# Self-attention's output projection in float32r high and low parts, on one Trainium2 core

## The chip, the cores and the metric

The kernel runs on one core of one Trainium2 chip. The metric is the time of one execution on the device, in microseconds; the profile's span runs from the first to the last instruction. TensorE (PE) multiplies, with its weight loads (PEld) recorded apart; VectorE (DVE), ScalarE (ACT) and GpSimd (POOL) do the rest, SyncE (SP) issues transfers. The engines run their own instruction streams in order and meet at semaphores.

## The reference, cut to what matters

One transformer block over x of 64 sequences of 64 rows and 256 features, with a context of 256 rows per sequence:

```python
x = x + xattn(layernorm(x), ctx, ctx, Wq, bq, Wk, bk, Wv, bv, Wo, bo)   # 16 heads of 16
x = x + attn(layernorm(x), w_qkv, b_qkv, w_out, b_out)                  # causal, 16 heads
x = x + ffn(layernorm(x), w_gate, w_up, w_down)                         # quantized to 8 bits

# inside attn:
y = einsum('bhqk,bhkd->bhqd', softmax(att), v)
return y.reshape(B, T, C) @ w_out + b_out
```

The change touches the last line alone: the product of y (256 features) with w_out (256 x 256).

## The kernel before, in words

Two sequences make a tile of 128 rows; there are NT = 32 tiles. The kernel goes through three stages in turn, each over all tiles: cross-attention (to about 565 us), self-attention (to about 770 us) and the feed-forward part. x stays in SBUF as `x_all`.

Nothing plans the work: the order on each engine is written out by hand, one function per engine, and every operation waits for counts of semaphores (`wait_ge`). Several wide products are done in split form: a float32 operand is rounded to a float32r part "h" by a ScalarE copy, the rest "l" is a subtraction on GpSimd, and TensorE adds three products, h·h, h·l and l·h. The projections to q, k and v of both attentions are done so (L297, L312, L665, L684). The output projection of self-attention is not: `pe_out2` (L745) takes the float32 tile `oT2` and `wout_sb`, two products over the two halves of 128 features.

One tile t of self-attention on TensorE (`body2`, L1222) is: scores of tile t + 1 (L696, L703); turning of the probabilities of t (L714); projection to q or k of a later pair (L665); turning of the spread inverse sums of t (L726); output projection of t - 1 (L750); projection to v of t + 2 (L684); turning of the normalized x of t + 5 (L656); product of probabilities and values of t (L739). Tiles 0 to 3 and 24 to 31 are written out, 4 to 23 run in a hardware loop, with semaphore counts computed from the loop's index. The output projection's result shares a PSUM bank with the turned x, so the turning waits for VectorE to have added the projection to `x_all` (`dve_y2`, L782).

VectorE's tile t (`body2`, L1413): `oT2` of t - 1, which is the product with the values times the turned inverse sums (`dve_o2`, L776); maximum and subtraction for the scores of t + 1 (L758, L763); layernorm statistics of t + 6 (L391 to L398); the residual sum `dve_y2` of t - 1; the sums of the exponentials and their inverse (L768, L772); normalized x (L403); v with its bias (L791).

ScalarE's tile t (`body2`, L1537): four copies that lay out v (L826); two copies of the turned probabilities (L844); exponentials of t + 1 (L838); the turned inverse sums (L834); q or k with bias (L808, L816); xnT and its rounded part xh (L796, L800). In the last three tiles the inverse sums come ahead of the exponentials, and in tile 30 the copy of the first quantized x of the feed-forward part (`act_xqt`, L1012) does too.

GpSimd's tile t (`body2`, L1660): spreads the inverse sums of t (`pool_rm2`, L866); block-diagonal keys of t + 2 (`pool_kbd4`, L858); rstd of t + 6 (L511); xl, the low part of xn of t + 5 (L851); the bias of the projection onto `x_all` (L873).

Weights of self-attention arrive during cross-attention. Its q, k, v weights are split there in three pieces of 128x512 (`act_w2h`, L594, `pool_w2l`, L598), one in each of the ScalarE tiles 22 to 24 and of the GpSimd tiles 23 to 25.

At the end of self-attention the stages overlap: TensorE's tiles 30 and 31 are written out (L1257 to L1281) with the first products of the feed-forward part between theirs, and VectorE does layernorm and quantization of the first tiles for that part.

Of the kernel before, what the change touches and what calls it, by code (L numbers as in the profile page):

```python
# [19 lines left out]
F32 = mybir.dt.float32  # L20
# [6 lines left out]
P = 128  # L27
L = 64
S = 256
D = 256  # L30
# [14 lines left out]
def block_kernel(nc, x, ctx_t, wq, bq, wk, bk, wv, bv, wo, bo, w_qkv, b_qk, b_v2, w_out, b_out,  # L45
# [8 lines left out]
    with ctx:  # L54
        def sb(name, shape, dt=F32):
            return ctx.enter_context(nc.sbuf_tensor(name, shape, dt))

        def sem(name):
            return ctx.enter_context(nc.semaphore(name))
# [30 lines left out]
        bqk_sb = sb("bqk_sb", [P, 2 * KT])  # L90
        bv2_sb = sb("bv2_sb", [P, D])
        wout_sb = sb("wout_sb", [P, KT, D])
        bout_sb = sb("bout_sb", [P, D])
        x_all = sb("x_all", [P, NT, D])

# [26 lines left out]
        r_sb = sb("r_sb", [P, KT, 2, L])  # L122
        o_prod = sb("o_prod", [P, KT, 2, L])
        oT = sb("oT", [P, KT, P])

# [110 lines left out]
        pv_mm = sem("pv_mm")  # L238
        op_done = sem("op_done")
        o_ev = sem("o_ev")  # L240
        y_mm = sem("y_mm")
        y_ev = sem("y_ev")

# [349 lines left out]

        def act_w2h(a, i):  # L594
            a.wait_ge(w2_in, 16 * len(SET2))
            nc.scalar.activation(w2h_p[:, i, :], wqkv_p[:, i, :], ACT.Copy).then_inc(w2h_split, 1)

        def pool_w2l(p, i):  # L598
            p.wait_ge(w2h_split, i + 1)
            nc.gpsimd.tensor_tensor(w2l_p[:, i, :], wqkv_p[:, i, :], w2h_p[:, i, :].bitcast(F32),  # L600
                                    ALU.subtract).then_inc(w2l_split, 1)

        b_set = sem("b_set")
        stats2 = sem("stats2")
# [138 lines left out]
            last.then_inc(pv2_mm, 1)  # L743

        def pe_out2(pe, t, turned=None):  # L745
            pe.wait_ge(o2_ev, t + 1)
            pe.wait_ge(y2_ev, t)
            pe.wait_ge(xh_done, t + 6 if turned is None else turned)
            for k in range(KT):
                last = nc.tensor.matmul(y2_ps, oT2[:, k, :], wout_sb[:, k, :],  # L750
                                        start=k == 0, stop=k == KT - 1)
            last.then_inc(y2_mm, 1)

        both = s_both.rearrange("p (a b) -> p a b", b=L)
# [21 lines left out]
        def dve_o2(v, t):  # L776
            v.wait_ge(pv2_mm, t + 1)
            v.wait_ge(r2_ev, t + 1)
            v.wait_ge(y2_mm, t)
            nc.vector.tensor_tensor(oT2[:], o2_ps, r2_sb, ALU.mult).then_inc(o2_ev, 1)  # L780

        def dve_y2(v, t):  # L782
# [36 lines left out]
        def act_v2(a, t, par):  # L819
# [4 lines left out]
            for i in range(2):  # L824
                for hh in range(2):
# [2 lines left out]
                        v2b[par][half(i), :].rearrange("p (j h e) -> p j h e", h=2, e=E)[:, :, hh, :],  # L828
                        ACT.Copy).then_inc(v2_ev, 1)

        def act_r2(a, t):
            a.wait_ge(r2_mm, t + 1)
            a.wait_ge(o2_ev, t)
            nc.scalar.activation(r2_sb, r2_ps, ACT.Copy).then_inc(r2_ev, 1)  # L834
# [19 lines left out]
        def pool_kbd4(p, t, n, s, j):  # L854
            p.wait_ge(kk_ev, n * 2 + 2)
            if not isinstance(t, int) or t > 1:
                p.wait_ge(s2_mm, t - 1)
            nc.gpsimd.tensor_tensor(  # L858
                kbd4[j][:], kT2[s][:, :, j * P:(j + 1) * P].unsqueeze(2).to_broadcast([P, KT, 4, P]),
                qm4_sb[:].unsqueeze(1).unsqueeze(3).to_broadcast([P, KT, 4, P]),  # L860
                ALU.mult).then_inc(kbd4_pool, 1)

        def pool_rm2(p, t):
            p.wait_ge(inv2_done, t + 1)
# [225 lines left out]
        with nc.Block() as block:  # L1090
# [43 lines left out]
            def _(pe):  # L1134
# [61 lines left out]
                pe_pv(pe, t, 0, False)  # L1196
                pe_xt2(pe, 1, x0_ps)
                pe_r(pe, t, 0)
                pe.wait_ge(w2l_split, 3)
                pe.wait_ge(qb_done, 2 * NT)  # L1200
                pe_k2(pe, 0, 0)
                pe_v2(pe, 0, 0, 0)
# [262 lines left out]
            def _(a):  # L1465
# [38 lines left out]
                    body(n * 2, n, 0)  # L1504
                    body(n * 2 + 1, n, 1)
                for i in range(4):
                    body(22 + i, 11 + i // 2, i % 2, w2=i if i < 3 else None)
                with a.Fori(13, NT // 2 - 1) as n:
                    body(n * 2, n, 0)
                    body(n * 2 + 1, n, 1)  # L1510
# [26 lines left out]
                def body2(t):  # L1537


                    early = t >= NT - 3  # L1540
                    act_v2(a, t, t % 2)
                    act_pt2(a, t)
                    if early:
                        act_r2(a, t)
                    if t == NT - 2:
                        act_xqt(a, 0)
                    if t + 1 < NT:
                        act_exp2(a, t + 1)
                    if not early:
                        act_r2(a, t)  # L1550
                    if t + 3 < NT:
                        n = (t + 3) // 2
                        if t % 2:
                            act_k2(a, n, n % 2)
                        else:
                            act_q2(a, n, n % 2)
                    if t + 5 < NT:
                        act_xt2(a, t + 5, (t + 5) // 2 % 2, (t + 5) % 2, xq_ps)
# [33 lines left out]
            @block.gpsimd  # L1592
            def _(p):
                p.wait_ge(const_set, 1)
                pool_rstd(p, LN1, 0)
                pool_c(p, 0, 0)
                pool_rstd(p, LN1, 1)
                pool_xl1(p, 0, 0)
                pool_xl1(p, 1, 1)
                pool_c(p, 0, 1)  # L1600
                p.wait_ge(w1_in, 16 * len(SET1))
                for j in range(2):
                    pool_xb(p, j, 0, j)

                def body(t, n, j, w2=None, ahead2=True):

                    if ahead2:
                        pool_rstd(p, LN1, t + 2)
                    pool_rm(p, t, 0)
                    if ahead2:  # L1610
                        pool_xb(p, t + 2, n + 1, j)
                    if j == 0:
                        pool_c(p, t + 1, 0)
                    if ahead2:
                        pool_xl1(p, t + 2, j)
                    if j == 1:
                        pool_c(p, t + 1, 0)
                    pool_rm(p, t, 1)
                    pool_c(p, t + 1, 1)
                    if w2 is not None:  # L1620
                        pool_w2l(p, w2)

                body(0, 0, 0)
                body(1, 0, 1)
                with p.Fori(1, 11) as n:
                    body(n * 2, n, 0)
                    body(n * 2 + 1, n, 1)
                body(22, 11, 0)
                for i in range(3):
                    body(23 + i, (23 + i) // 2, (23 + i) % 2, i)  # L1630
                with p.Fori(13, NT // 2 - 1) as n:
                    body(n * 2, n, 0)
                    body(n * 2 + 1, n, 1)
                body(NT - 2, NT // 2 - 1, 0, ahead2=False)


                t = NT - 1
                pool_rstd(p, LN2, 0)
                pool_rm(p, t, 0)
                pool_rstd(p, LN2, 1)  # L1640
                pool_xl(p, 0, 0, 0)
                pool_rstd(p, LN2, 2)
                pool_xl(p, 1, 0, 1)
                p.wait_ge(wq_step, 36)
                pool_kbd4(p, 0, 0, 0, 0)
                pool_rstd(p, LN2, 3)
                pool_rm(p, t, 1)
                pool_kbd4(p, 1, 0, 0, 1)
                pool_xl(p, 2, 1, 0)
                pool_rstd(p, LN2, 4)  # L1650
                pool_xl(p, 3, 1, 1)
                for i in range(4):
                    pool_xb2(p, i)
                pool_rstd(p, LN2, 5)
                pool_xb2(p, 4)
                pool_xl(p, 4, 0, 0)
                pool_xb2(p, 5)
                p.wait_ge(r_mm, 2 * NT)

                def body2(t):  # L1660
                    pool_rm2(p, t)
                    if t + 2 < NT:
                        n = (t + 2) // 2
                        pool_kbd4(p, t + 2, n, n % 2, t % 2)
                    if t == NT - 5:
                        pool_rstd3(p, 0)
                    if t + 6 < NT:
                        pool_rstd(p, LN2, t + 6)
                    if t + 5 < NT:
                        pool_xl(p, t + 5, (t + 5) // 2 % 2, (t + 5) % 2)  # L1670
                    if t + 6 < NT:
                        pool_xb2(p, t + 6)

                for t in range(NT - 3):
                    body2(t)
                pool_fgu(p, 0, 0)
                pool_rstd3(p, 1)
                body2(NT - 3)
                body2(NT - 2)
                pool_fgu(p, 1, 1)  # L1680
                body2(NT - 1)
                pool_shift3(p, 2)

                def body(t, par):
                    pool_fd_h(p, t, par)
                    if t + 2 < NT:
                        pool_fgu(p, t + 2, par)
                    if t + 3 < NT:
                        pool_shift3(p, t + 3)
                    if t > 0:  # L1690
                        pool_fin(p, t - 1, 1 - par)

                for t in range(NT):
                    body(t, t % 2)
                pool_fin(p, NT - 1, 1)
# [40 lines left out]
```

## Time and profile before

| | |
|---|---|
| median of 3 runs | 913.46 us (912.77 to 914.16) |
| profiled execution | 913.29 us, span 911.5 us |
| PE busy | 875.0 us (96%) |
| PEld busy | 732.8 us (80%) |
| DVE busy | 758.0 us (83%) |
| ACT busy | 695.5 us (76%) |
| POOL busy | 431.4 us (47%) |
| granted TensorE clock, mean | 0.997 |
| L750, output projection: matmuls | 128, 33.1 us |

Busy times are of single engines and overlap. A matmul is pipelined: its recorded duration is longer than the distance to the next one, so the cost of a group is read from the distance of its start to that of the next group, or from the chain of waits, and not from the sum of durations. "Idle" in brackets is the time that the engine stood still before an operation, with what released it.

### The profile page before, as it was taken

Reading aid. Unit: us, or ns where it says so; the run is one execution under the profiler, and the core shown is the slowest. Engines: PE = TensorE matmul, PEld = TensorE weight load, DVE = VectorE, ACT = ScalarE, POOL = GpSimd, SP = SyncE. Lnnn points to the kernel's source line nnn. Section 1 sums busy time; section 2 is a strip of 40 time slices with the busy share of each in tenths; the row PEclk is TensorE's granted clock in tenths of the full one; section 3 lists DMA queues with packets and bytes.
Section 4 is the critical chain, followed back from the end, with each engine's and each line's share of the span. In section 5 each row is a group of like instructions: output and inputs, shape, how many; then the busy total and the mean of one; then the engine's idle time right before and its main releaser. Section 6 shows DMA issues by size and latency. Waiting matters only on the chain.

```text
span 911.5 us, 28303 instructions
## 1 busy us (share of the span) xinstructions
PE 875.0 (96%) x9650; PEld 732.8 (80%) x9666; DVE 758.0 (83%) x1587; ACT 695.5 (76%) x2046; POOL 431.4 (47%) x643
## 2 busy tenths in 40 slices
PE   6999999999999999999999997999999998999997
PEld 5888888888988888888889886888787886666664
DVE  5878878888888888877877876988888888999995
ACT  4777887776776777777777765777777778899996
POOL 3333333333233333333433327676666653677775
PEclk9999999999999999999999999999999999999999
DMA  6222111111110111111111100000000000001001
GB/s 183 96 88 82 41 46 30 42 49 29 41 46 29 41 46 39 31 46 41 32 43 40 35 2 1 3 2 0 1 0 0 0 3 2 23 31 36 29 33 37
DMA packets 31637, 31.86 MB, mean 35 GB/s; under 512 B 3280, under 2 KB 30800, under 8 KB 31568
## 3 DMA queue, kind: packets, MB, share of 16 engines
q1 hardware_dynamic: 30448, 30.47, 11.0%
q10 hardware_dynamic: 1120, 0.59, 0.2%
q8 instruction: 28, 0.46, 0.2%
q14 instruction: 41, 0.34, 0.1%
HBM read 26.86 MB, written 4.19 MB: 34 GB/s over the span
## 4 chain that ended last, share of the span: by engine, by line
PE 78%; ACT 12%; issue 4%; DVE 4%; DMA 0%; POOL 0%; ACTq 0%; DVEq 0%; SPq 0%; POOLq 0%
PE psum L342 11%; PE psum L297 9%; PE psum L329 9%; PE psum L312 9%; PE psum L368 6%; PE psum L665 5%; ACT probs L1017 4%; PE psum L703 3%; PE psum L714 3%; PE psum L377 3%; PE psum L284 3%; PE psum L750 3%; ACT probs L503 3%; PE psum L684 2%; PE psum L350 2%
## 5 line engine op out<-in xcount | busy, mean ns | idle before, releaser
L503 ACT ACTIVATE probs<-psum,nmax 128x256 f32<-128x256 f32 x512 | 237.3, 487 | 63.3 <-DVE nmax L460 62.4
L460 DVE TENSOR_REDUCE nmax<-psum 128x2 f32<-128x512 f32 x256 | 158.9, 683 | 24.3 <-PE psum L329 23.6
L511 POOL TENSOR_TENSOR rstd<-vare,minus_half 128x1 f32<-128x1 f32 x96 | 53.1, 553 | 153.8 <-DVE vare L398 151.3
L342 PE MATMUL psum<-id_sb,probs 128*128 128x128 f32 x1024 | 124.6, 273 | 0.5 <-ACT probs L503 0.5
L527 POOL TENSOR_TENSOR cl<-c_sb,ch 128x512 fp32r<-128x512 f32 x64 | 81.6, 1274 | 78.8 <-ACT ch L478 78.8
L342 PEld LDWEIGHTS psum<-id_sb,probs 128*128 128x128 f32 x1024 | 112.9, 140 | 3.4 <-ACT probs L503 2.8
L484 ACT ACTIVATE probsT<-psum 128x512 f32<-128x512 f32 x160 | 89.4, 603 | 30.7 <-PE psum L342 30.5
L503 ACT ACTIVATION_READ_ACCUMULATOR probs<-psum,nmax 128x1 f32 x512 | 112.6, 220 | 0.0
L534 POOL TENSOR_TENSOR rm<-rinv,hm_sb 128x256 f32<-128x256 f32 x64 | 39.7, 620 | 120.7 <-DVE rinv L437 120.7
L329 PE MATMUL psum<-k_sb,qb 32*128 32x256 f32 x1024 | 88.8, 401 | 3.8 <-DVE k_sb L413 1.8
L329 PEld LDWEIGHTS psum<-k_sb,qb 32*128 32x128 f32 x1024 | 62.1, 184 | 15.4 <-issue 10.8
L368 PE MATMUL psum<-probsT,v_sb 128*32 128x128 f32 x2048 | 69.2, 276 | 0.0
L368 PEld LDWEIGHTS psum<-probsT,v_sb 128*32 128x32 f32 x2048 | 52.0, 109 | 21.1 <-issue 20.7
L430 DVE COPY probsT<-psum 128x512 f32<-128x512 f32 x96 | 63.2, 658 | 0.3
L858 POOL TENSOR_TENSOR w_all<-c_sb,qm_sb 128x1024 f32<-128x1024 f32 x32 | 60.6, 1893 | 3.0 <-ACT c_sb L808 3.0
L444 DVE TENSOR_TENSOR o_prod<-psum,r_sb 128x256 f32<-128x256 f32 x64 | 27.0, 422 | 40.9 <-issue 34.9
L312 PE MATMUL psum<-wvh,ch 128*128 128x256 f32 x256 | 60.2, 317 | 0.0
L297 PE MATMUL psum<-ch,wkh 128*128 128x256 f32 x256 | 56.9, 304 | 2.2 <-DVE wkl L1310 1.6
L838 ACT ACTIVATE w_all<-w_all 128x1024 f32<-128x1024 f32 x32 | 33.9, 1058 | 27.4 <-DVE w_all L763 27.4
L408 DVE TENSOR_TENSOR v_sb<-psum,bv_sb 128x512 f32<-128x512 f32 x64 | 43.9, 686 | 11.9 <-PE psum L312 11.8
L297 PE MATMUL psum<-cl,wkh 128*128 128x256 f32 x256 | 51.7, 283 | 0.0
L297 PE MATMUL psum<-ch,wkl 128*128 128x256 f32 x256 | 51.3, 282 | 0.0
(141 smaller groups left out, 2334.9 us busy)
## 6 DMA issues: line engine op xcount, KB each, us to landing
c_sb<-in_ctx_t SPq DMA_DIRECT2D x64, 256.0 KB, 2.7
x_sb<-in_x SPq DMA_DIRECT2D x32, 128.0 KB, 2.4
out<-y_sb SPq DMA_DIRECT2D x32, 128.0 KB, 1.7
w_all<-in_w_gate SPq DMA_DIRECT2D x1, 1024.0 KB, 6.5
w_all<-in_w_up SPq DMA_DIRECT2D x1, 1024.0 KB, 5.7
w_all<-in_w_down SPq DMA_DIRECT2D x1, 1024.0 KB, 5.8
wqkv_sb<-in_w_qkv SPq DMA_DIRECT2D x1, 768.0 KB, 5.7
wk_sb<-in_wk ACTq DMA_DIRECT2D x1, 256.0 KB, 3.9
```

The source lines that it names most:

```text
L297: last = nc.tensor.matmul(k_ps[:, m, :], w[:, k, cols], c[s][:, k, :], start=n + k == 0, stop=n == 2 and k == KT - 1)
L312: last = nc.tensor.matmul(v_ps[:, kh, :], c[s][:, k, keys], w[:, k, :], start=n + k == 0, stop=n == 2 and k == KT - 1)
L329: last = nc.tensor.matmul(sp[c][:, m * S:(m + 1) * S], qb[m][rows, 2 * j + s, :, :].rearrange("p h q -> p (h q)"), k_sb[rows, m, :], start ...
L342: last = nc.tensor.transpose(sp[g][:, c:c + P], probs[:, 2 * g + u, kh * P:(kh + 1) * P], id_sb[:])
L368: last = nc.tensor.matmul(op[32 * c:32 * c + 32, m * P:(m + 1) * P], v_sb[s][:, kh, 32 * j:32 * j + 32], probsT[:, 2 * c + m, kh, :], star ...
L430: nc.vector.tensor_copy(probsT[:, 2 * g:2 * g + 2, :, :].rearrange("p a b c -> p (a b c)"), sp[g]).then_inc(pt_dve, 1)
L460: nc.vector.tensor_reduce(nmax[:, 2 * g:2 * g + 2], sp[g].rearrange("p (u s) -> p u s", u=2), AX.X, ALU.max, negate=True).then_inc(max_don ...
L484: nc.scalar.activation(probsT[:, 2 * g:2 * g + 2, :, :].rearrange("p a b c -> p (a b c)"), sp[g], ACT.Copy).then_inc(pt_act, 1)
L503: nc.scalar.activation(probs[:, j, :], sp[g][:, u * S:(u + 1) * S], ACT.Exp, bias=nmax[:, j:j + 1], accum_out=rsum[:, j:j + 1]).then_inc(e ...
L511: nc.gpsimd.tensor_tensor(rstd[:], vare[:], minus_half[:], ALU.pow).then_inc(ln.rstd_done, 1)
L527: nc.gpsimd.tensor_tensor(cl[s][:], c_sb[s][:], ch[s][:].bitcast(F32), ALU.subtract).then_inc(cl_done, 1)
L858: nc.gpsimd.tensor_tensor(kbd4[j][:], kT2[s][:, :, j * P:(j + 1) * P].unsqueeze(2).to_broadcast([P, KT, 4, P]), qm4_sb[:].unsqueeze(1).uns ...
```

## The change

The output projection of tiles 0 to 29 is done in split form. `w_out` is split once, as a fourth piece of `act_w2h` and `pool_w2l` (ScalarE tile 25, GpSimd tile 26; GpSimd's loop over cross-attention tiles starts two tiles later for it, tiles 26 and 27 being written out). In every tile ScalarE copies `oT2` to `oh`, rounded to float32r (`act_oh2`, behind the v copies and ahead of the copies of the turned probabilities), and GpSimd subtracts (`pool_ol2`, behind the spreading of the inverse sums and ahead of the block-diagonal keys). `pe_out2` waits for that and issues six float32r matmuls of 128x256. Tiles 30 and 31 stay in float32. `dve_o2`, which overwrites `oT2`, waits for the low part of the tile before and not for its projection, except in the last tile.

```diff
         def act_w2h(a, i):
             a.wait_ge(w2_in, 16 * len(SET2))
-            nc.scalar.activation(w2h_p[:, i, :], wqkv_p[:, i, :], ACT.Copy).then_inc(w2h_split, 1)
+            if i < 3:
+                nc.scalar.activation(w2h_p[:, i, :], wqkv_p[:, i, :], ACT.Copy).then_inc(w2h_split, 1)
+            else:
+                nc.scalar.activation(w2oh[:], wout_sb[:], ACT.Copy).then_inc(w2h_split, 1)
...
+                nc.gpsimd.tensor_tensor(w2ol[:], wout_sb[:], w2oh[:].bitcast(F32),
+                                        ALU.subtract).then_inc(w2l_split, 1)
...
         def pe_out2(pe, t, turned=None):
-            pe.wait_ge(o2_ev, t + 1)
             pe.wait_ge(y2_ev, t)
             pe.wait_ge(xh_done, t + 6 if turned is None else turned)
-            for k in range(KT):
-                last = nc.tensor.matmul(y2_ps, oT2[:, k, :], wout_sb[:, k, :],
-                                        start=k == 0, stop=k == KT - 1)
+            if isinstance(t, int) and t >= NT - 2:
+                pe.wait_ge(o2_ev, t + 1)
+                for k in range(KT):
+                    last = nc.tensor.matmul(y2_ps, oT2[:, k, :], wout_sb[:, k, :],
+                                            start=k == 0, stop=k == KT - 1)
+                last.then_inc(y2_mm, 1)
+                return
+            pe.wait_ge(ol2_done, t + 1)
+            for n, (o, w) in enumerate(((oh, w2oh), (oh, w2ol), (ol, w2oh))):
+                for k in range(KT):
+                    last = nc.tensor.matmul(y2_ps, o[:, k, :], w[:, k, :],
+                                            start=n + k == 0, stop=n == 2 and k == KT - 1)
             last.then_inc(y2_mm, 1)
...
         def dve_o2(v, t):
             v.wait_ge(pv2_mm, t + 1)
             v.wait_ge(r2_ev, t + 1)
-            v.wait_ge(y2_mm, t)
+            if t < NT - 1:
+                v.wait_ge(ol2_done, t)
+            else:
+                v.wait_ge(y2_mm, t)
...
+        def act_oh2(a, t):
+            a.wait_ge(o2_ev, t + 1)
+            a.wait_ge(y2_mm, t)
+            nc.scalar.activation(oh[:], oT2[:], ACT.Copy).then_inc(oh2_done, 1)
...
+        def pool_ol2(p, t):
+            p.wait_ge(oh2_done, t + 1)
+            nc.gpsimd.tensor_tensor(ol[:], oT2[:], oh[:].bitcast(F32), ALU.subtract)\
+              .then_inc(ol2_done, 1)
...
                     act_v2(a, t, t % 2)
+                    if 0 < t < NT - 1:
+                        act_oh2(a, t - 1)
                     act_pt2(a, t)
...
                     pool_rm2(p, t)
+                    if 0 < t < NT - 1:
+                        pool_ol2(p, t - 1)
                     if t + 2 < NT:
```

## Rows read from the trace of the kernel before

**Rows 1.** One stretch: its us; busy us of PE, PEld, DVE, ACT, POOL; TensorE clock

```profile
600.00:620.00 20.00, 19.82 (x253) 15.88 (x253) 17.48 (x34) 15.11 (x36) 13.50 (x17) 1.00 0.00 1
```

**Rows 2.** Chain of waits: start, us on the chain, what

```profile
576.74 0.87 PE psum L750 x4
...
662.23 0.86 PE psum L750 x4
663.10 0.71 PE psum L684 x6
...
753.89 0.88 PE psum L750 x4
...
767.10 0.49 ACT xq L1006
```

**Rows 3.** Timeline of ScalarE, one tile: start, us, operation, [idle before]

```profile
664.52 0.38 ACT L800 ACTIVATE ch<-psum 128x256 fp32r<-128x256 f32 x1
664.92 1.31 ACT L826 ACTIVATE v<-v2b 64x128 f32<-64x128 f32 x4
666.76 0.60 ACT L844 ACTIVATE probsT<-psum 128x512 f32<-128x512 f32 x1 [0.53 <-PE psum L714]
```

**Rows 4.** Timeline of GpSimd, the same tile

```profile
660.47 1.90 POOL L858 TENSOR_TENSOR w_all<-c_sb,qm_sb 128x1024 f32<-128x1024 f32 x1
663.00 0.55 POOL L511 TENSOR_TENSOR rstd<-vare,minus_half 128x1 f32<-128x1 f32 x1 [0.64 <-DVE vare L398]
665.05 0.75 POOL L851 TENSOR_TENSOR cl<-xnT,ch 128x256 fp32r<-128x256 f32 x1 [1.50 <-ACT ch L800]
...
666.45 0.62 POOL L866 TENSOR_TENSOR rm<-rinv,ones 128x256 f32<-128x256 f32 x1
```

**Rows 5.** Timeline of VectorE, the same tile

```profile
662.77 0.15 DVE L398 TENSOR_SCALAR vare<-mv 128x1 f32<-128x1 f32 x1
663.13 0.42 DVE L785 TENSOR_TENSOR x_all<-psum,x_all 128x256 f32<-128x256 f32 x1 [0.21 <-PE psum L750]
...
665.46 0.41 DVE L780 TENSOR_TENSOR oT<-psum,r_sb 128x256 f32<-128x256 f32 x1
```

**Rows 6.** Groups by line and shape: busy us, mean ns of one, idle before

```profile
L527 POOL TENSOR_TENSOR cl<-c_sb,ch 128x512 fp32r<-128x512 f32 x64 | 81.6, 1274 | 78.8 <-ACT ch L478 78.8
L478 ACT ACTIVATE ch<-c_sb 128x512 fp32r<-128x512 f32 x64 | 40.7, 637 | 0.0
L826 ACT ACTIVATE v<-v2b 64x128 f32<-64x128 f32 x128 | 39.4, 308 | 3.0 <-PE psum L739 0.3
```

**Rows 7.** Timeline of TensorE, the same tile

```profile
662.07 1.03 PE L750 MATMUL psum<-wout_sb,oT 128*128 128x256 f32 x4
662.75 0.59 PE L684 MATMUL psum<-w2h,ch 128*128 128x256 f32 x2
...
663.80 0.41 PE L656 MATMUL psum<-id_sb,xn 128*128 128x128 f32 x2
664.14 0.65 PE L739 MATMUL psum<-probsT,v 128*32 128x64 f32 x32
```

**Rows 8.** Timelines of the handover, tiles 29 to 31, engines as named

```profile
763.19 0.62 POOL L866 TENSOR_TENSOR rm<-rinv,ones 128x256 f32<-128x256 f32 x1 [3.15 <-DVE rinv L772]
763.30 0.41 DVE L780 TENSOR_TENSOR oT<-psum,r_sb 128x256 f32<-128x256 f32 x1
764.14 1.03 PE L750 MATMUL psum<-wout_sb,oT 128*128 128x256 f32 x4
765.00 0.38 PE L1038 MATMUL psum<-id_sb,xq 128*128 128x128 f32 x2
765.42 0.38 ACT L1012 ACTIVATE xqT<-psum 128x256 bf16<-128x256 f32 x1 [0.70 <-PE psum L1038]
766.13 1.06 ACT L838 ACTIVATE w_all<-w_all 128x1024 f32<-128x1024 f32 x1 [0.33 <-DVE w_all L763]
```

**Rows 9.** Timeline of ScalarE in cross-attention, where a weight piece would stand

```profile
445.32 0.47 ACT L503 ACTIVATE probs<-psum,nmax 128x256 f32<-128x256 f32 x1 [0.67 <-DVE nmax L460]
```

More of the change, by code:

```diff
@@ L92, in block_kernel @@
         wout_sb = sb("wout_sb", [P, KT, D])
+        w2oh, w2ol = sb("w2oh", [P, KT, D], F32R), sb("w2ol", [P, KT, D], F32R)
         bout_sb = sb("bout_sb", [P, D])
@@ L124, in block_kernel @@
         oT = sb("oT", [P, KT, P])
+        oh, ol = sb("oh", [P, KT, P], F32R), sb("ol", [P, KT, P], F32R)
         qT2 = [sb(f"qT2{s}", [P, KT, 2 * P]) for s in range(2)]
@@ L240, in block_kernel @@
         o_ev = sem("o_ev")
+        oh2_done = sem("oh2_done")
+        ol2_done = sem("ol2_done")
         y_mm = sem("y_mm")
@@ L595, in act_w2h @@
             a.wait_ge(w2_in, 16 * len(SET2))
-            nc.scalar.activation(w2h_p[:, i, :], wqkv_p[:, i, :], ACT.Copy).then_inc(w2h_split, 1)
+            if i < 3:
+                nc.scalar.activation(w2h_p[:, i, :], wqkv_p[:, i, :], ACT.Copy).then_inc(w2h_split, 1)
+            else:
+                nc.scalar.activation(w2oh[:], wout_sb[:], ACT.Copy).then_inc(w2h_split, 1)
         def pool_w2l(p, i):
             p.wait_ge(w2h_split, i + 1)
-            nc.gpsimd.tensor_tensor(w2l_p[:, i, :], wqkv_p[:, i, :], w2h_p[:, i, :].bitcast(F32),
-                                    ALU.subtract).then_inc(w2l_split, 1)
+            if i < 3:
+                nc.gpsimd.tensor_tensor(w2l_p[:, i, :], wqkv_p[:, i, :], w2h_p[:, i, :].bitcast(F32),
+                                        ALU.subtract).then_inc(w2l_split, 1)
+            else:
+                nc.gpsimd.tensor_tensor(w2ol[:], wout_sb[:], w2oh[:].bitcast(F32),
+                                        ALU.subtract).then_inc(w2l_split, 1)
         b_set = sem("b_set")
@@ L778, in dve_o2 @@
             v.wait_ge(r2_ev, t + 1)
-            v.wait_ge(y2_mm, t)
+            if t < NT - 1:
+                v.wait_ge(ol2_done, t)
+            else:
+                v.wait_ge(y2_mm, t)
             nc.vector.tensor_tensor(oT2[:], o2_ps, r2_sb, ALU.mult).then_inc(o2_ev, 1)
@@ L1198, in _ @@
                 pe_r(pe, t, 0)
-                pe.wait_ge(w2l_split, 3)
+                pe.wait_ge(w2l_split, 4)
                 pe.wait_ge(qb_done, 2 * NT)
@@ L1506, in _ @@
                 for i in range(4):
-                    body(22 + i, 11 + i // 2, i % 2, w2=i if i < 3 else None)
+                    body(22 + i, 11 + i // 2, i % 2, w2=i)
                 with a.Fori(13, NT // 2 - 1) as n:
@@ L1628, in _ @@
                 body(22, 11, 0)
-                for i in range(3):
+                for i in range(4):
                     body(23 + i, (23 + i) // 2, (23 + i) % 2, i)
-                with p.Fori(13, NT // 2 - 1) as n:
+                body(27, 13, 1)
+                with p.Fori(14, NT // 2 - 1) as n:
                     body(n * 2, n, 0)
```

## The prediction

> **What bounds the kernel now.** I read the table of engines by stage first, then the chain of waits, then the timeline of each engine through one tile of self-attention, and last the stretch where self-attention hands over to the feed-forward part.
>
> The change lives in self-attention. In a 20 us stretch of it TensorE is busy 19.82 us at the full granted clock (1.00), VectorE 17.48, ScalarE 15.11, GpSimd 13.50 [rows 1]: only TensorE has no room. The chain agrees. From the first output projection on it (576.74) to the last (753.89) it runs through TensorE alone, one projection a tile, 28 of them: tiles 0 to 27, 177.15 us / 27 = 6.56 us apart. Behind the last one the chain changes to VectorE and ScalarE [rows 2]. So a nanosecond of TensorE counts 28 times, and in the last tiles an operation put on ScalarE or GpSimd may count instead.
>
> **What goes and what comes on TensorE.** A projection in float32 is two products, recorded as four matmuls. It takes 0.86 to 0.88 us of the chain [rows 2]: the first starts at 662.07, the first of the value projection behind it is issued at 662.75 while the fourth still runs, and the chain puts the end at 663.10. The new form is three products over two halves, six float32r matmuls of 128x256, which is the very shape of the value projection behind it: six take 0.71 us, 0.118 each [rows 2]. Per tile 0.864 - 0.71 = 0.154 us, and 28 x 0.154 = 4.31 us. Bounds: 0.86 - 0.71 = 0.15 gives 4.2 us, 0.88 - 0.71 = 0.17 gives 4.8.
>
> The Trainium skill, "FP8 and Floating Point Precision", section "TensorE Precision Notes", says that true FP32 makes four passes through the array, so two products are 8 passes against 6 single ones; as an estimate from that page the new form would take 0.864 x 6/8 = 0.65 us and the 28 tiles would give 6.0 us. The measured 0.71 us of the same shape disagrees with that ratio.
>
> **Does the new input come in time?** The old projection waited only for VectorE's oT2. The new one waits for oT2, then ScalarE's rounded copy oh, then GpSimd's difference ol. Behind that wait in TensorE's queue stand the value projection, the turning of the next xn and the product with the values. No row shows the two new operations in this place, so I price them. oh is a copy of 128x256 from SBUF on ScalarE: between 0.31 (a copy of 128 columns) and 0.64 (512 columns) [rows 6]; interpolated, 0.31 + 128/384 x 0.33 = 0.42 us. ol has the form of GpSimd's xl, 128x256 to float32r: 0.75 us [rows 4]; below it the 0.62 of the spreading of the inverse sums [rows 4], above it 1.27 for twice the columns [rows 6].
>
> The steps, in the tile of the rows. oT2 is ready at 665.46 + 0.41 = 665.87 [rows 5]. ScalarE finishes the v2 copies at 664.92 + 1.31 = 666.23 and then sits idle 0.53 us before the copies of the turned probabilities at 666.76 [rows 3]; oh takes 666.23 to 666.65 and fits into that idle time. Without that cover it would push those copies, which TensorE wants only for the product with the values some 4 us later (664.14 + 6.56 = 670.70 [rows 7]). GpSimd spreads the inverse sums first, 666.45 to 667.07 [rows 4], then does ol, 667.07 to 667.82. TensorE wants it at 662.07 + 6.56 = 668.63 [rows 7]: 0.8 us early. With both upper prices it is 666.87 for oh and 667.07 + 1.27 = 668.34 for ol, still in time. So the wait costs nothing in the steady tiles.
>
> What ol delays on GpSimd: the block-diagonal keys (660.47 to 662.37) and all behind them move 0.75 us back. The keys then end at 663.12 and the scores that need them start behind the product with the values, after 664.14. rstd waits for VectorE 0.64 us before 663.00, so it moves only 0.11. GpSimd idles 1.50 us before xl, which doesn't move [rows 4].
>
> What is late next? In the hardware loop TensorE turns xn at 663.80, although the value projection ends at 663.10 + 0.71 = 663.81 by the model of the chain and earlier by its issue times: its queue first waits for VectorE's residual sum, 663.13 + 0.42 = 663.55 [rows 5, 7]. That sum follows the projection, so it has to move forward by the same 0.154 or the gain stays there. VectorE finished its previous operation at 662.77 + 0.15 = 662.92 and idled 0.21 us [rows 5]; the sum can start at 662.98. It fits, with 0.06 us to spare: the thinnest cover in this forecast.
>
> **Costs of nothing.** In cross-attention ScalarE rounds one more 128x512 piece (w_out, 0.64 us as a context copy of that size [rows 6]); it goes in front of exponentials before which ScalarE idles 0.67 us [rows 9], and without that cover it costs at most 0.64 once. GpSimd's piece is 1.3 us once, as the low part of a context tile of that size [rows 6]; it goes to the end of a tile's work there, and the first projection, which wants it, comes at 576.74, with six tiles of cross-attention between. That GpSimd's loop is written out for two tiles more, and four more tiles in SBUF: nothing. VectorE's wait for the low part in place of the projection is released earlier than the old one.
>
> **The handover, where it costs.** Tiles 28 and 29 still use the new form, while the chain has left TensorE. Take tile 29 in the old times. Its oT2 is ready at 763.30 + 0.41 = 763.71; oh lasts to 764.13; the step from ScalarE to GpSimd takes 0.15 (xh ends at 664.90, xl starts at 665.05 [rows 3, 4]), so ol lasts from 764.28 to 765.03; the inverse sums are spread at 763.81 and don't hold it [rows 8]. The old projection started at 764.14, the new one at 765.08, and it ends 0.71 later at 765.79. Behind it TensorE turns the first quantized xq (765.00 before, now 765.83); ScalarE's copy of that follows 0.42 later (765.42, now 766.25) and the last tile's exponentials are queued behind the copy: 766.13 before, released by VectorE, now 766.25 + about 0.33 = 766.58 [rows 8]. That is 0.45 us late, and the next link of the chain, ScalarE's xq at 767.10 [rows 2], stands right behind them in ScalarE's queue. So I charge 0.45 us. With the lower prices (0.31, 0.62) it is 0.45 - 0.11 - 0.13 = 0.21, with the upper (0.64, 1.27) 0.45 + 0.22 + 0.52 = 1.19. Tile 28 is late by about as much, but VectorE, which is on the path there, wants its result only about then: up to 0.1 us. The feed-forward part behind is only moved.
>
> **Sum.** The profiled execution took 913.29 us (span 911.5), 0.17 below the median of 913.46. 913.29 - 4.31 + 0.45 = 909.43; against the median 909.60. I say 909.5. The bounds put it between 913.3 - 4.8 + 0.2 = 908.7 and 913.5 - 4.2 + 1.2 = 910.5.
>
> **Rivals.**
> 1. *VectorE's residual sum takes over the place of the projection.* For: 0.06 us of cover only, and VectorE is busy 17.48 of 20 us. Against: VectorE starts its round when the scores are done, so it moves with TensorE, and it does idle there. It would bite in the 20 tiles of the hardware loop (4 to 23); if the sum can't move at all, 20 x 0.154 = 3.1 us are lost: up to 912.6, half of it 911.1.
> 2. *A ring through GpSimd, slower.* ol frees the projection; 663.13 - 662.07 - 0.154 = 0.91 later the residual sum starts, 0.67 later xn is turned, 1.10 later xh is done on ScalarE, 0.15 to xl, 1.40 to the spreading, 0.62 for it, then the next ol, 0.75: 5.60 us [rows 3 to 5, 7]. The period wanted is 6.41, so the ring is slack by 0.8. It decides from an ol of 1.56 us (gain gone at 1.71). At 1.90, the price of GpSimd's longest operation here [rows 4], the ring is 6.75 and the 28 tiles lose 28 x 0.19 = 5.3 us; with 0.45 + 1.15 at the handover about 920. Against: xl has the same form at 0.75.
> 3. *The gain is the larger one.* A float32r matmul could stream in half the time of one of the projection's four, 0.864/4/2 = 0.108: six take 0.65 us, 28 x 0.216 = 6.0 us are saved, and the time is 913.5 - 6.0 + 0.45 = 907.9. For: the value projection's 0.118 may hold something that comes with its place. Against: that it is the same shape, right behind. (The rule that gives this ratio is the one from "FP8 and Floating Point Precision" of the Trainium skill above.)
> 4. *The float32r parts are in time, but the handover costs its upper price and the first rival costs half*: 911.8. This is the case of no change.
>
> **How the numbers follow.** The forecast 0.70; the first rival alone 0.13 (0.05 of it above 911.6); the ring 0.07 (0.04 slower, 0.03 between); the larger gain 0.05; the fourth and what I don't see 0.05 (0.01 faster, 0.02 same, 0.02 slower). What a measurement can tell from no change is 0.2%, 1.8 us: under 911.6 counts as faster. Faster 0.70 + 0.08 + 0.05 + 0.01 = 0.84, same 0.05 + 0.03 + 0.02 = 0.10, slower 0.06. The range goes from 908.3 (a little under the lower bound) to 911.8 (most of the first rival) and leaves out the larger gain, the far end of the first rival and the ring.
>
> **What would show it.** In the profile after, right: the projection's line shows six matmuls a tile at 0.12 us spacing and 0.71 us on the chain, tiles 6.41 us apart, no idle TensorE time released by GpSimd's ol before tile 28, ScalarE's idle time before the turned probabilities down from 0.53 to about 0.1, VectorE's before the residual sum from 0.21 to about 0.05, and the last exponentials about 0.45 us later than the 12.2 us they now stand behind the last projection on the chain. Wrong: TensorE waiting for ol in the steady tiles (the ring), the turning of xn moving away from the value projection (the first rival), spacing near 0.108 (the third), or a delay of over 1.2 us at the handover.

## The result and the profile after

The changed kernel takes 910.85 us (median of 8 runs, 909.51 to 912.78), the kernel before 914.15 us (8 runs, 912.77 to 915.70): 3.3 us less, ratio 0.9962 with a 95% interval of 0.9952 to 0.9972. The forecast was 909.5, range 908.3 to 911.8, 3.96 us less than the 913.46 it started from; over eight runs the kernel before itself came out 0.69 us higher. One of the six executions of the last version in the table below took 961.14 us at a mean granted clock of 0.85 and is left out of its ratio.

The profiled execution has a span of 907.7 us against 911.5. Tile by tile, by the starts of the product with the values (L739 before, L752 after) and of the last tile's exponentials, from the timelines:

| | before | after | difference |
|---|---|---|---|
| tile 0's product with the values starts | 571.97 | 571.52 | -0.45 |
| tile 27's | 749.24 | 744.69 | -4.55 |
| mean distance of tiles 0 to 27 | 6.565 | 6.414 | -0.151 |
| from tile 27's to the last exponentials | 16.90 | 17.67 | +0.77 |
| from the last exponentials to the end | 145.34 | 145.34 | 0 |

Of the 0.45 us ahead of tile 0, 0.25 are there at the first tile of cross-attention (24.62 against 24.37), before anything of the change could act. The rest is no more than executions differ by: in the traces of the changed kernel and its variants below, which have the same code up to there, tile 0's product starts between 571.52 and 574.25. The change itself gives 177.27 - 173.17 = 4.10 us in the 27 distances, gives 0.77 back behind tile 27's product, and so comes to 3.33; the medians say 3.30.

The output projection of tile 27 stands behind tile 27's product, so its gain lies inside the 0.77. The residual sum that this projection releases divides the two cleanly. It starts 182.82 us after tile 0's product before the change and 178.57 after it: 4.25 us for 28 projections, 0.152 each. From that sum to the last exponentials it takes 11.34 us before and 12.27 after, and these 0.93 us are the handover's own cost.

What answers to [rows 2] in the chain of waits of the changed kernel (start, us on the chain, what):

```profile
659.74 0.70 PE psum L771 x6
660.44 0.72 PE psum L697 x6
661.18 0.41 PE psum L669 x2
```

The projection (L771) has gone from 0.86 to 0.70 us. Its new inputs are in time. ScalarE, GpSimd and TensorE in one tile of the changed kernel, from their timelines (columns as in [rows 3, 4, 7]; L858 is the rounded copy oh, L894 the low part ol, L900 the spreading of the inverse sums, L887 the keys):

```profile
662.30 1.31 ACT L850 ACTIVATE v<-v2b 64x128 f32<-64x128 f32 x4
663.63 0.42 ACT L858 ACTIVATE oh<-oT 128x256 fp32r<-128x256 f32 x1
664.15 1.09 ACT L873 ACTIVATE probsT<-psum 128x512 f32<-128x512 f32 x2
...
662.43 0.73 POOL L880 TENSOR_TENSOR cl<-xnT,ch 128x256 fp32r<-128x256 f32 x1 [1.38 <-ACT ch L824]
...
663.81 0.62 POOL L900 TENSOR_TENSOR rm<-rinv,ones 128x256 f32<-128x256 f32 x1
664.39 0.73 POOL L894 TENSOR_TENSOR ol<-oT,oh 128x256 fp32r<-128x256 f32 x1
665.09 1.89 POOL L887 TENSOR_TENSOR w_all<-c_sb,qm_sb 128x1024 f32<-128x1024 f32 x1
...
665.93 0.48 PE L771 MATMUL psum<-w2oh,oh 128*128 128x256 f32 x2
666.25 0.40 PE L771 MATMUL psum<-w2ol,oh 128*128 128x256 f32 x2
666.48 0.40 PE L771 MATMUL psum<-w2oh,ol 128*128 128x256 f32 x2
```

oh takes 0.42 us and sits in ScalarE's former idle time; the 0.53 us in brackets of [rows 3] are gone and the copies of the turned probabilities begin 0.10 us behind it. ol ends at 664.39 + 0.73 = 665.12, 0.81 us ahead of the projection at 665.93. GpSimd still idles 1.38 us ahead of xl (1.50 in [rows 4]).

### The profile page after: what moved, and what is told of

Read it like the earlier page. It is cut to its first block, busy times and chain, and to the rows that moved or that the text cites. A ratio compares the mean times of both kernels' runs of the same rounds, so it can differ in the third digit from the quotient of the medians.

```text
span 907.7 us, 28492 instructions
## 1 busy us (share of the span) xinstructions
PE 870.0 (96%) x9710; PEld 730.9 (81%) x9726; DVE 757.4 (83%) x1587; ACT 705.2 (78%) x2077; POOL 452.3 (50%) x674
## 4 chain that ended last, share of the span: by engine, by line
PE 78%; ACT 12%; issue 4%; DVE 4%; POOL 1%; DMA 0%; ACTq 0%; DVEq 0%; SPq 0%; POOLq 0%
PE psum L348 11%; PE psum L303 9%; PE psum L335 9%; PE psum L318 9%; PE psum L374 6%; PE psum L678 5%; ACT probs L1051 4%; PE psum L716 3%; PE psum L727 3%; PE psum L383 3%; PE psum L290 3%; ACT probs L509 3%; PE psum L697 2%; PE psum L771 2%; PE psum L356 2%
## 5 line engine op out<-in xcount | busy, mean ns | idle before, releaser
L887 POOL TENSOR_TENSOR w_all<-c_sb,qm_sb 128x1024 f32<-128x1024 f32 x32 | 60.6, 1894 | 3.0 <-ACT c_sb L832 3.0
L867 ACT ACTIVATE w_all<-w_all 128x1024 f32<-128x1024 f32 x32 | 33.9, 1061 | 26.0 <-DVE w_all L784 26.0
```

The costliest lines, as they stand in the source:

```text
L887: nc.gpsimd.tensor_tensor(kbd4[j][:], kT2[s][:, :, j * P:(j + 1) * P].unsqueeze(2).to_broadcast([P, KT, 4, P]), qm4_sb[:].unsqueeze(1).uns ...
```

## The experiments

All are compared by the same three readings: mean distance of tiles 0 to 27, time from tile 27's product with the values to the last exponentials ("handover", the gain of tile 27's projection included), and the time where it was taken often enough. Single executions differ by up to 4 us (913.45 to 917.51 in 23 of the kernel before), so the kernels that ran once are read by their traces.

| kernel | mean distance | handover | time against the kernel before |
|---|---|---|---|
| before | 6.565 | 16.90 | |
| changed | 6.414 | 17.67 | 0.9962 (0.9952 to 0.9972) |
| all added work, product in float32 | 6.571 | 17.72 | one run: 914.63 |
| low part's product left out | 6.296 | 17.55 | one run: 908.13 |
| low part behind the keys | 7.582 | 20.34 | one run: 945.66 |
| rstd first | 6.420 | 17.32 | one run: 910.99 |
| float32 from tile 28 | 6.420 | 17.19 | one run: 912.00 |
| both | 6.416 | 16.77 | 0.9958 (0.9942 to 0.9975) |
| turning behind the values | 6.519 | 18.04 | 0.9999 (0.9989 to 1.0009) |
| both, and turning behind | 6.517 | 16.91 | 0.9978 (0.9968 to 0.9989) |
| both, and loop written out | 6.257 | 16.77 | 0.9906 (0.9892 to 0.9919) |
| before, loop written out | 6.409 | 16.90 | 0.9956 (0.9941 to 0.9972) |

### Is it the matmuls? All the added work, with the product in float32

```diff
-            for n, (o, w) in enumerate(((oh, w2oh), (oh, w2ol), (ol, w2oh))):
-                for k in range(KT):
-                    last = nc.tensor.matmul(y2_ps, o[:, k, :], w[:, k, :], ...
+            for k in range(KT):
+                last = nc.tensor.matmul(y2_ps, oT2[:, k, :], wout_sb[:, k, :], ...
...
-            if t < NT - 1:
-                v.wait_ge(ol2_done, t)
-            else:
-                v.wait_ge(y2_mm, t)
+            v.wait_ge(y2_mm, t)
```

> All of the change stays (the split weights, the rounded copy on ScalarE, the difference on GpSimd, TensorE's wait for it), but the product itself is done in float32 from oT2 as before, with VectorE's old wait. Theory A (the gain is the matmuls' spacing alone; the added work is covered in the steady tiles and costs only at the handover): tiles 6.56 us apart in the hardware loop as before the change (6.41 after it), and from tile 27's product with the values to the last tile's exponentials about 17.7 us as after the change (16.89 before it); so in all about 0.8 us slower than before. Rival B (part of the gain comes from elsewhere: oT2 free earlier, other places of the tiles, other order): tiles under 6.5 us. Rival C (the added work presses on the steady tiles too and eats part of a larger gain): tiles over 6.6 us.

Measured: 6.571 us a tile and a handover of 17.72. Its chain of waits shows the projection at its old size again, and the next one a tile later:

```profile
655.97 0.86 PE psum L770 x4
656.84 0.71 PE psum L697 x6
...
662.54 0.87 PE psum L770 x4
```

So the copy, the subtraction and the later wait cost the steady tiles 0.006 us each and the handover 0.82, and the whole gain per tile, 6.571 - 6.414 = 0.157, is the six matmuls in the place of four. Rivals B and C fall. This run also puts back VectorE's old wait ahead of oT2, so by itself it can't tell the matmuls from an oT2 that is free earlier; the traces do, as VectorE stands idle ahead of oT2 in none of tiles 0 to 26, neither before the change, nor after it, nor here.

### How thin is VectorE's cover? Four matmuls

The product of ol with the high part of w_out is left out; the wait for ol stays.

```diff
-            for n, (o, w) in enumerate(((oh, w2oh), (oh, w2ol), (ol, w2oh))):
+            for n, (o, w) in enumerate(((oh, w2oh), (oh, w2ol))):
...
-                                            start=n + k == 0, stop=n == 2 and k == KT - 1)
+                                            start=n + k == 0, stop=n == 1 and k == KT - 1)
```

> The product of the low part of oT2 with the high part of w_out is left out (TensorE still waits for the low part): four float32r matmuls, 0.47 us in place of 0.71. It tests how thin VectorE's cover before the residual sum is. If that sum now holds the turning of xn (it can't start before the layernorm statistics are done, and 0.05 us or less of idle time is left there): tiles about 6.35 us apart in the loop, 0.06 under the 6.41 after the change, and TensorE idle some 0.2 us more ahead of the turning. If the sum doesn't hold it: 6.41 - 0.24 = 6.17 us.

Measured: 0.24 us of TensorE's work less, 0.118 us a tile gained. In between the two forecasts, and on the side of the first. The timelines show who holds it. First VectorE in the changed kernel (the layernorm's vare, then the residual sum), then VectorE and TensorE with four matmuls (the value projection L697, then the turning L669):

```profile
660.26 0.15 DVE L404 TENSOR_SCALAR vare<-mv 128x1 f32<-128x1 f32 x1
660.48 0.42 DVE L809 TENSOR_TENSOR x_all<-psum,x_all 128x256 f32<-128x256 f32 x1
```

```profile
660.52 0.15 DVE L404 TENSOR_SCALAR vare<-mv 128x1 f32<-128x1 f32 x1
660.60 0.42 DVE L809 TENSOR_TENSOR x_all<-psum,x_all 128x256 f32<-128x256 f32 x1
...
660.78 0.40 PE L697 MATMUL psum<-w2h,cl 128*128 128x256 f32 x2
661.27 0.41 PE L669 MATMUL psum<-id_sb,xn 128*128 128x128 f32 x2
```

After the change the sum starts 0.22 us behind the start of vare, with no idle time of VectorE left in brackets; with four matmuls it starts 0.08 behind it, as early as VectorE can, and TensorE turns xn at 661.27, 0.25 us after the sum's end at 661.02 (that step is the loop's, see below), although its last pair of the value projection was issued at 660.78. So the cover was there: 0.05 us of idle time in the median tile of the loop, as forecast, and about 0.14 when it is counted to the sum's earliest start. With it used up, half of the next 0.24 us of TensorE's time came up against VectorE.

### The ring through GpSimd: low part behind the keys

```diff
                     pool_rm2(p, t)
-                    if 0 < t < NT - 1:
-                        pool_ol2(p, t - 1)
                     if t + 2 < NT:
                         n = (t + 2) // 2
                         pool_kbd4(p, t + 2, n, n % 2, t % 2)
+                    if 0 < t < NT - 1:
+                        pool_ol2(p, t - 1)
```

> GpSimd does the low part behind the block-diagonal keys and not ahead of them: 1.86 us later. Ring theory (low part, projection, residual sum, turning, xh, xl, bias, spreading, low part; 5.60 us as I summed it): with the keys inside it the ring is 7.46 us and sets the period, tiles 7.4 to 7.5 us apart, TensorE idle about 1 us a tile in front of the projection, in all about 28 x 1.05 = 29 us slower than after the change. Rival (GpSimd idles 1.35 us a tile, so only its order changes, and the projection has 0.8 us of cover): tiles 6.41 us, or at most 6.41 + 1.06 for the first and then unchanged.

Measured: 7.582 us a tile, 945.66 us (one run), some 35 us over the changed kernel: 27 x 1.168 = 31.5 in the tiles and 2.7 at the handover. GpSimd and TensorE:

```profile
660.30 1.90 POOL L887 TENSOR_TENSOR w_all<-c_sb,qm_sb 128x1024 f32<-128x1024 f32 x1
662.15 0.74 POOL L894 TENSOR_TENSOR ol<-oT,oh 128x256 fp32r<-128x256 f32 x1
...
663.03 0.48 PE L771 MATMUL psum<-w2oh,oh 128*128 128x256 f32 x2 [0.70 <-POOL ol L894]
```

The projection starts 0.14 us after ol ends, and TensorE idles for it in every tile. The ring is real; its sum of 7.46 was 0.12 short. The step from ol to the projection, which I had at nothing, takes 0.14, and the residual sum starts 0.98 behind the projection in place of 0.91; some other steps are a little shorter. In the changed kernel GpSimd is busy 15.94 of 20 us (600 to 620) and idles over a microsecond a tile, and still the order of two of its operations is worth 35 us. That the low part stands ahead of the keys is what makes the change pay.

### The handover, cause by cause

"Rstd first" moves one line in GpSimd's tile 27; "float32 from tile 28" changes the bound in `pe_out2` from NT - 2 to NT - 4, with the same shift in the three places that make and wait for oh and ol.

```diff
                 def body2(t):
+                    if t == NT - 5:
+                        pool_rstd3(p, 0)
                     pool_rm2(p, t)
...
-                    if t == NT - 5:
-                        pool_rstd3(p, 0)
```

> In tile 27 GpSimd does the first rstd of the feed-forward part ahead of the inverse sums, the low part and the keys, and not behind them. If VectorE's 0.33 us of idle time before xn in tile 27 comes from that rstd being queued behind the low part, it goes, and from tile 27's product with the values to the last exponentials it takes 17.68 - 0.33 = 17.35 us. Rival: VectorE is late there for another reason (the residual sum, its own work): 17.7 us stays.

> Tiles 28 and 29 also stay in float32, without the rounded copy and the low part (0 to 27 as after the change). If the second part of the handover's cost is the queue oT2, copy, low part, projection, turning of xq, its copy, last exponentials, then those exponentials are again released by VectorE's subtraction, and from tile 27's product with the values to them it takes 17.67 - 0.47 = 17.2 us (16.9 before the change, the rest being the rstd of tile 27). Rival (the float32 products of tiles 28 and 29 are themselves on the path there): 17.5 us or more.

> Both together: the first rstd of the feed-forward part ahead on GpSimd in tile 27, and tiles 28 to 31 in float32. If the two causes are all of it: 16.9 us from tile 27's product with the values to the last exponentials, as before the change, tiles 6.41 us apart on the mean as after it; 0.78 us faster than the changed kernel, so 0.9953 of the kernel before. Rival (they overlap): 17.2 us, 0.9958.

Measured: 17.32 with the first (17.35 expected), 17.19 with the second (17.2), 16.77 with both (16.9). Each is about as large as read from the trace of the changed kernel, and they nearly add up: 0.35 and 0.48 alone, 0.90 together. Counted from tile 27's residual sum, the kernel with both takes 11.35 us to the last exponentials, against 11.34 before the change, so these two are the whole cost of the handover. The changed kernel's trace first: GpSimd and VectorE in tile 27, and then the chain of waits through the queue of tile 29:

```profile
744.17 0.55 POOL L517 TENSOR_TENSOR rstd<-vare,minus_half 128x1 f32<-128x1 f32 x1
...
744.06 0.42 DVE L809 TENSOR_TENSOR x_all<-psum,x_all 128x256 f32<-128x256 f32 x1 [0.83 <-PE psum L771]
744.82 0.41 DVE L409 TENSOR_SCALAR xn<-x_all,mv,rstd 128x256 f32<-128x256 f32 x1 [0.33 <-POOL rstd L517]
```

```profile
759.16 0.34 DVE oT L804
759.52 0.43 ACT oh L858
760.01 0.74 POOL ol L894
760.89 0.94 PE psum L771 x6
761.83 0.23 PE psum L1072 x2
...
762.37 0.89 ACT w_all L867
```

VectorE stands 0.33 us for an rstd that GpSimd does behind the low part and the keys; before the change that rstd ends at 747.98, a whole microsecond ahead of xn, which starts without idle time:

```profile
747.43 0.55 POOL L511 TENSOR_TENSOR rstd<-vare,minus_half 128x1 f32<-128x1 f32 x1
748.98 0.41 DVE L403 TENSOR_SCALAR xn<-x_all,mv,rstd 128x256 f32<-128x256 f32 x1
```

And the last exponentials (L867) hang on the copy, the low part, the projection and the turning of xq. With both causes taken away the same places read, VectorE with rstd first and ScalarE with both:

```profile
746.16 0.40 DVE L409 TENSOR_SCALAR xn<-x_all,mv,rstd 128x256 f32<-128x256 f32 x1
```

```profile
763.03 0.38 ACT L1046 ACTIVATE xqT<-psum 128x256 bf16<-128x256 f32 x1 [0.70 <-PE psum L1072]
763.75 1.06 ACT L867 ACTIVATE w_all<-w_all 128x1024 f32<-128x1024 f32 x1 [0.33 <-DVE w_all L784]
```

No idle time ahead of xn, and the exponentials are again released by VectorE, with the 0.70 and 0.33 us in brackets that stood in [rows 8]. In time the version is 0.9958 (0.9942 to 0.9975): the 0.9 us that the traces show between it and the changed kernel are less than the runs can tell.

### Turning xn behind the product with the values

```diff
+                    pe_pv2(pe, t)
                     if ahead5:
                         if not first:
                             pe.wait_ge(y2_ev, t)
                         pe_xt2(pe, t + 5, xq_ps)
-                    pe_pv2(pe, t)
```

> The changed kernel, but TensorE turns xn behind the product with the values and not ahead of it, so that the residual sum has 0.6 us more. If TensorE's idle 0.17 us ahead of the turning in the hardware loop is the wait for the residual sum: 6.48 - 0.15 = 6.33 us a tile on the loop's mean, 20 tiles, 3 us less in all (0.993 of the kernel before). If it is TensorE's own queue (waits against a register's value) the gap only moves: 6.48 us and 0.996. If the ring through GpSimd (now some 0.6 us longer) binds: over 6.5 us.

> The edits of the two before it together: if they are independent, 0.78 us and what the turning behind the values gives add up (0.992 of the kernel before if it gives 3 us, 0.995 if nothing).

Both missed: 6.519 us a tile and the whole gain of the change lost (0.9999); with the handover freed 0.9978. Of the three readings that I had given, the third fits the number (6.56 on the loop's mean), but not its cause, GpSimd, which still idles 1.47 us ahead of xl. The product with the values now starts here, ScalarE's turned inverse sums beside it:

```profile
663.36 0.40 PE L697 MATMUL psum<-w2h,cl 128*128 128x256 f32 x2
663.82 0.65 PE L752 MATMUL psum<-probsT,v 128*32 128x64 f32 x32
664.40 0.44 PE L669 MATMUL psum<-id_sb,xn 128*128 128x128 f32 x2
...
663.22 0.37 ACT L863 ACTIVATE r_sb<-psum 128x256 f32<-128x256 f32 x1
```

The inverse sums, which stand behind the exponentials in ScalarE's queue, end at 663.59, and the product, which waits for them (its result lies in the PSUM bank they are read from), starts 0.23 us later. In the changed kernel the turning stood in the shadow of that wait. I read this as a second ring (scores, maximum, subtraction, exponentials, inverse sums, product with the values, scores) that is about 6.15 us long with the turning outside it (6.52, the distance of two tiles here, less 0.37 for the turning), and 6.02 in the tiles outside the loop (6.39 less 0.37). That is argued from these rows; no run took it apart. If it holds, saving matmuls alone can't bring TensorE's tile much under that; with four matmuls the tiles outside the loop were at 6.12 already, and there it was VectorE's residual sum that held them.

### The hardware loop

The prediction put the idle time ahead of the turning down to the residual sum. The loop can be taken away by itself: in the kernel with the handover freed, and in the kernel before the change.

```diff
-                with pe.Fori(1, NT // 4 - 2) as q:
+                for q in range(1, NT // 4 - 2):
                     for i in range(4):
                         body2(q * 4 + i, q * 2 + i // 2, i)
```

> The kernel with the handover freed (rstd first, float32 from tile 28), with TensorE's hardware loop over tiles 4 to 23 written out as the tiles around it are. If the 0.23 us by which a loop tile is longer than a written-out one (6.48 and 6.25 on the means after the change) are the loop's own (its turn-around and the waits against computed counts): all tiles at 6.25 us, 20 x 0.23 = 4.6 us faster than with the loop, 0.991 of the kernel before. If it is VectorE's residual sum that holds the turning of xn there: only the turn-around goes, about 6.41 us a tile, 1.3 us, 0.9945. If fetching five times as many instructions costs: tiles over 6.5 us.

> The kernel before the change with the same loop written out: by the first reading 20 x (6.63 - 6.41) = 4.3 us faster than before the change, 0.995; so that the change with its handover freed gives the same 0.15 to 0.16 us a tile with the loop or without.

Measured: 906.09 us, 0.9906 (0.9892 to 0.9919), against 914.72 before; the kernel before with the loop written out 0.9956 (0.9941 to 0.9972). The first reading is met: with the handover freed and the loop written out, tiles are 6.257 us apart on the mean. The chain of waits there:

```profile
608.83 0.70 PE psum L771 x6
609.53 0.72 PE psum L697 x6
610.25 0.24 PE psum L669 x2
```

The turning takes 0.24 us of the chain, where it took 0.41 in the changed kernel above. The timelines say where that time was: the start of the value projection, the residual sum and the turning, first in the loop of the changed kernel, then written out:

```profile
660.28 0.40 PE L697 MATMUL psum<-w2h,ch 128*128 128x256 f32 x2
660.48 0.42 DVE L809 TENSOR_TENSOR x_all<-psum,x_all 128x256 f32<-128x256 f32 x1
661.18 0.41 PE L669 MATMUL psum<-id_sb,xn 128*128 128x128 f32 x2
```

```profile
659.37 0.40 PE L697 MATMUL psum<-w2h,ch 128*128 128x256 f32 x2
659.57 0.42 DVE L809 TENSOR_TENSOR x_all<-psum,x_all 128x256 f32<-128x256 f32 x1
660.09 0.41 PE L669 MATMUL psum<-id_sb,xn 128*128 128x128 f32 x2
```

From the value projection to the turning it is 0.87 us in the median tile of the loop (0.90 in the one shown) and 0.72 written out: 0.15 us a tile. In the loop the turning does wait for the residual sum. It starts 0.24 us behind the sum's end in the median (0.28 in the tile shown), before the change, after it, and with four matmuls too, where TensorE stands idle 0.1 us longer for it. Written out, the same step takes 0.09 us, and TensorE is only then done with the value projection. So the wait is VectorE's and its length is the loop's; that it comes from the counts which TensorE's queue has to compute there is argued, as the run takes the loop away as a whole. With the turning behind the product (the version before this one), the product shows the same step behind the inverse sums: 0.24 us in the loop, 0.10 in the tiles outside it. The rest of the 0.23 is the loop's turn-around: every fourth tile the scores start 0.83 to 0.89 us behind the start of the product with the values, in place of 0.59. With or without the loop the change gives the same: 6.409 - 6.257 = 0.152 us. The version with the handover freed and the loop written out beats both kernels by more than the change does.

## Why the prediction was right, and where it wasn't

- *TensorE decides, and a projection costs 0.154 us less*: right. 0.86 to 0.70 on the chain, 0.151 a tile over 27 distances, 0.157 against the same kernel with the product in float32. The shape of the value projection was the right row to price it by. The ratio of passes from the Trainium skill ("FP8 and Floating Point Precision", "TensorE Precision Notes"), the third rival, would have made it 0.65 us; the group's 0.70 us disagrees.
- *The low part is in time, 0.8 us early*: right, 0.81. Its prices were right too: 0.42 and 0.73 us measured, 0.42 and 0.75 estimated.
- *28 times*: right. The chain of the changed kernel still goes through the 28th projection, tile 27's, and VectorE's residual sum behind it starts 4.25 us earlier, counted from tile 0's product; forecast 4.31:

```profile
749.35 0.72 PE psum L771 x6
```

- *The handover costs 0.45 us*: mis-sized, 0.93. The queue that I had worked out is there and costs 0.48 (17.67 to 17.19 when tiles 28 and 29 are taken out of it). What was missing is another operation on the list of those that ol delays on GpSimd: the prediction went through keys, rstd and xl of a steady tile, but in tile 27 the first rstd of the feed-forward part stands behind the keys, and VectorE waits for it. That is 0.35 us (17.67 to 17.32); both together are 0.90.
- *TensorE's queue waits for the residual sum ahead of the turning*: right in the loop, and incomplete. What makes the loop's tiles longer is not that the sum is late but that the step behind it takes 0.24 us there, against 0.09 written out. That the sum has to move forward and just can holds: it is VectorE that stops half of the next 0.24 us of savings.
- The first rival was wrong about this change and right about the next one; the ring was slack as computed and binds as computed (7.58 for 7.46) when the order on GpSimd is turned.

The sum forecast a saving of 4.31 - 0.45 = 3.86 us, rounded up to 3.96 by saying 909.5. The traces show 4.25 - 0.93 = 3.32, and the medians 3.30. So nearly all of the difference is the handover, 0.48 us; the price of a tile accounts for 0.06.

## What to carry to other kernels

Price a replaced matmul group by the nearest group of the same shape and type on the chain, not by a ratio of passes, and count only those places where the chain goes through it. When an operation is put into a queue that has idle time, go through everything behind it in that queue, in the last tiles too, where other operations stand; and compute the ring that it joins, since an engine with idle time in every tile can still set the period by its order. A stretch that is written out beside the same stretch in a hardware loop is a measurement of the loop: compare their distances before optimizing inside.

## What I had not expected of the hardware

- A tile of some 85 matmuls in TensorE's hardware loop took 0.23 us longer than the same tile written out (6.48 and 6.25 us); writing 20 tiles out gave 4 to 5 us of 911 to 915. The longer program moved 0.64 MB over the profile's instruction queue (q8) in place of 0.46, and the 6.257 us a tile include whatever that cost.
- A subtraction of 0.73 us was worth some 35 us by its place in the queue of an engine that idles over a microsecond a tile.
